# Three six-row products of a GNN gate block placed back to back on TensorE

## The edit

The product of the degree rows into `psR` moves from first to last of its four; the ones into `psI` and `psZ` follow right behind it, ahead of the `psN` product, and bring their waits for `npre_done` and `z_ready` with them. The number and the shapes of the products stay.

```diff
                 h = hT[v][:, :] if t == 0 else h1[:, cols(b)]
                 if g >= 1:
                     pe.wait_ge(r_ready, g)
-                pe.wait_ge(degl_in[d], (g // 3 + 1) * 32)
-                nc.tensor.matmul(psR[:, :], WB[t][:, r_], degl[d][:, :], start=True, stop=False)
                 if t == 0:
                     pe.wait_ge(hT_ready, b + 1)
                 else:
                     pe.wait_ge(updated, b + 1)
-                nc.tensor.matmul(psR[:, :], WH[t][:, 0:P], h, start=False, stop=False)
+                nc.tensor.matmul(psR[:, :], WH[t][:, 0:P], h, start=True, stop=False)
                 pe.wait_ge(scan_a, g + 1)
                 nc.tensor.matmul(psR[:, :], WA[t][:, r_], aT[v][:, :], start=False, stop=False)
                 pe.wait_ge(scanned, g + 1)
-                nc.tensor.matmul(psR[:, :], WD[t][:, r_], dhT[v][:, :], start=False, stop=True).then_inc(r_done, 1)
+                nc.tensor.matmul(psR[:, :], WD[t][:, r_], dhT[v][:, :], start=False, stop=False)
+                pe.wait_ge(degl_in[d], (g // 3 + 1) * 32)
+                nc.tensor.matmul(psR[:, :], WB[t][:, r_], degl[d][:, :], start=False, stop=True).then_inc(r_done, 1)
+                if g >= 1:
+                    pe.wait_ge(npre_done, g)
+                nc.tensor.matmul(psI[:, :], WB[t][:, n_], degl[d][:, :], start=True, stop=False)
+                if g >= 1:
+                    pe.wait_ge(z_ready, g)
+                nc.tensor.matmul(psZ[:, :], WB[t][:, z_], degl[d][:, :], start=True, stop=False)
                 if g >= 1:
                     pe.wait_ge(rh_done, g)
                 nc.tensor.matmul(psN[:, :], WH[t][:, 2 * P:3 * P], h, start=True, stop=True).then_inc(n_done, 1)
-                if g >= 1:
-                    pe.wait_ge(npre_done, g)
-                nc.tensor.matmul(psI[:, :], WB[t][:, n_], degl[d][:, :], start=True, stop=False)
                 nc.tensor.matmul(psI[:, :], WA[t][:, n_], aT[v][:, :], start=False, stop=False)
                 nc.tensor.matmul(psI[:, :], WD[t][:, n_], dhT[v][:, :], start=False, stop=True).then_inc(i_done, 1)
-                if g >= 1:
-                    pe.wait_ge(z_ready, g)
-                nc.tensor.matmul(psZ[:, :], WB[t][:, z_], degl[d][:, :], start=True, stop=False)
                 nc.tensor.matmul(psZ[:, :], WH[t][:, P:2 * P], h, start=False, stop=False)
```

## What the kernel has to compute

```python
deg = jax.ops.segment_sum(jnp.ones(edges.shape[0], h.dtype), dst, num_segments=n_nodes)
has_msg = (deg > 0)[:, None]
for t in range(2):
    m = jnp.concatenate([h[src], h[dst]], axis=-1) @ W_msg[t].T + b_msg[t]
    agg = jax.ops.segment_sum(m, dst, num_segments=n_nodes)
    gi = agg @ W_ih[t].T + b_ih[t]
    gh = h @ W_hh[t].T + b_hh[t]
    r = jax.nn.sigmoid(ir + hr)      # i*, h*: thirds of gi and gh
    z = jax.nn.sigmoid(iz + hz)
    n = jnp.tanh(inn + r * hn)
    h = jnp.where(has_msg, (1.0 - z) * n + z * h, h)
out = _layernorm(x + h)
```

## The kernel as it stood

| | |
|---|---|
| median of 3 runs | 1190.7 us |
| profiled execution, its own time / span | 1191.98 / 1190.2 us |
| busy over the span: PE, DVE, ACT, POOL | 1087.4, 895.3, 765.4, 788.8 us |
| 300 to 450 us (first round): PE, DVE, ACT busy of 150 us | 148.63, 131.86, 139.31 us; TensorE clock 1.00 |
| 700 to 900 us (second round): PE, DVE, ACT busy of 200 us | 200.00, 146.45, 106.74 us; TensorE clock 1.00 |
| DVE's waits with a known releaser, 300 to 450 us | ACT zz L699 7.5 us, ACT psV L742 4.4 us, ACT rn L704 1.2 us |
| PE's waits with a known releaser, whole span | DMA srcbuf 27.1 us in 2, DVE L834 25.9 us in 1, DVE aT 9.8 us in 1, DVE h L953 5.0 us in 1, ACT above L734 4.0 us in 8 |

### Its profile

How to read it: one execution, slowest core, us unless ns; L and a number is a source line. 1 busy time by engine, 2 the same in 40 slices (tenths; PEclk the granted TensorE clock), 3 DMA queues, 4 the chain that set the end, 5 groups by cost and what they waited for, 6 DMA issues and landing times.

```text
span 1190.2 us, 15486 instructions
## 1 busy us (share of the span) xinstructions
PE 1087.4 (91%) x3894; PEld 505.2 (42%) x3894; DVE 895.3 (75%) x2176; ACT 765.4 (64%) x1904; POOL 788.8 (66%) x791
## 2 busy tenths in 40 slices
PE   1699999999999999999908999999999999999990
PEld 1344444444444444444403444444444444444430
DVE  2688998888898898988933767677677777777762
ACT  0167689899898999989862455455545554554341
POOL 6776567666767677675017277777777777777735
PEclk9799999999999999999968999999999999999995
DMA  4579889999999999999844344444444444434310
GB/s 107 163 268 307 259 291 337 337 316 341 308 342 334 320 342 330 320 327 340 289 167 122 101 118 131 126 131 114 131 129 125 119 130 129 129 111 111 105 39 32
DMA packets 121671, 246.29 MB, mean 207 GB/s; under 512 B 27887, under 2 KB 52691, under 8 KB 121582
## 3 DMA queue, kind: packets, MB, share of 16 engines
q1 hardware_dynamic: 92206, 193.72, 47.3%
q0 software_dynamic: 25088, 49.87, 15.8%
q10 hardware_dynamic: 4288, 1.71, 0.6%
HBM read 143.84 MB, written 102.93 MB: 207 GB/s over the span
## 4 chain that ended last, share of the span: by engine, by line
PE 51%; DVE 18%; ACT 16%; issue 6%; DMA 5%; SPq 2%; POOL 1%; DVEq 0%; ACTq 0%; POOLq 0%
ACT lnbuf L720 9%; PE psR L545 5%; PE psI L556 5%; PE psZ L561 5%; PE psR L547 4%; PE psR L549 4%; PE psI L557 4%; PE psN L552 4%; PE psZ L562 4%; PE psZ L563 4%; DVE st L983 4%; DMA h_rows<-rows 3%; PE psV L590 2%; PE psS L519 2%; DVE aT L906 2%
## 5 line engine op out<-in xcount | busy, mean ns | idle before, releaser
L720 ACT ACTIVATE lnbuf<-lnbuf,small 128x128 f32<-128x128 f32 (+1 forms) x784 | 321.2, 487 | 4.2 <-DVE small L972 3.5
L439 POOL DMA_INDIRECT out_rows<-h,idx x196 | 215.6, 1100 | 92.6 <-issue 60.0
L407 POOL DMA_INDIRECT srcbuf<-h_rows,pos x196 | 189.6, 968 | 129.5 <-issue 121.3
L407 POOL DMA_INDIRECT srcbuf<-in_x,idx x188 | 187.7, 998 | 105.6 <-issue 54.9
L407 POOL DMA_INDIRECT dstbuf<-in_x,idx x188 | 178.9, 951 | 57.3 <-issue 55.8
L704 ACT ACTIVATE rn<-rn,bias 128x512 f32<-128x512 f32 x98 | 70.8, 722 | 136.5 <-DVE rn L935 136.4
L983 DVE BATCH_NORM_STATS2 st<-lnbuf 128x6 f32<-128x256 f32 x392 | 147.9, 418 | 1.3 <-DMA lnbuf<-in_x 1.2
L692 ACT ACTIVATE rn<-psR,bias 128x512 f32<-128x512 f32 x98 | 66.7, 681 | 120.2 <-PE psR L549 120.1
L949 DVE TENSOR_TENSOR dd<-zz,dd 128x512 f32<-128x512 f32 x98 | 67.7, 691 | 101.0 <-ACT zz L699 99.2
L906 DVE TENSOR_TENSOR_SCAN aT<-same,aT,psS 128x512 f32<-128x512 bf16 x96 | 122.2, 1273 | 3.1 <-PE psS L519 3.1
L699 ACT ACTIVATE zz<-psZ,bias 128x512 f32<-128x512 f32 x98 | 66.6, 680 | 83.7 <-PE psZ L563 83.4
(11 more groups left out here) (191 smaller groups left out, 1861.9 us busy)
## 6 DMA issues: line engine op xcount, KB each, us to landing
lnbuf<-in_x SPq DMA_DIRECT2D x97, 512.0 KB, 7.4
out_rows<-lnbuf SPq DMA_DIRECT2D x97, 512.0 KB, 6.9
same<-rows_d SPq DMA_DIRECT2D x98, 128.0 KB
h_rows<-srcbuf SPq DMA_DIRECT2D x49, 256.0 KB, 4.6
xd_spill<-dstbuf SPq DMA_DIRECT2D x49, 256.0 KB, 4.6
h_rows<-rows SPq DMA_DIRECT2D x49, 256.0 KB
deg_rep<-deg_d SPq DMA_DIRECT2D x49, 256.0 KB, 3.4
dstbuf<-xd_spill SPq DMA_DIRECT2D x49, 256.0 KB, 3.0
```

The source lines that it names most:

```text
L407: nc.gpsimd.indirect_dma_start(out=buf[:, tcol(t)], out_offset=None, in_=rows_of, in_offset=bass.IndirectOffsetOnAxis(ap=index(t), axis=0) ...
L439: nc.gpsimd.indirect_dma_start(out=out, out_offset=bass.IndirectOffsetOnAxis(ap=idx[:, 2, c:c + 1], axis=0), in_=h1[:, tcol(c)], in_offset ...
L720: last = nc.scalar.activation(lnbuf[s % LN_RING][0:n, r, :], lnbuf[s % LN_RING][0:n, r, :], ACT.Identity, bias=small[v][0:n, 4, c:c + 1], ...
```

## Forecast, written ahead of the run

TensorE alone was taken to bound the second round, ScalarE and VectorE to pace the first. 29 us from the second round, taken as 27, and almost nothing from the first gave 1164 us, range 1152 to 1174.

## Measured

The kernel now needs 2.8% less time.

| | before | after |
|---|---|---|
| median | 1190.73 us (1190.51 to 1191.04) | 1157.24 us (1156.05 to 1159.27, 4 runs) |
| ratio, 95% interval | | 0.9724 (0.9712 to 0.9736) |
| profiled execution's span | 1190.2 us | 1156.1 us |
| PE busy over the span | 1087.4 us | 1038.9 us |
| DVE, ACT, POOL busy | 895.3, 765.4, 788.8 us | 893.1, 764.3, 787.2 us |

The account below looks back on a forecast made before the run.

Parts of the forecast that it names:

- The price of the shape: Second round, TensorE: a lone six-row product costs 0.51 us, 0.30 of it for entering and leaving the shape; three back to back 0.93.
- two float32 products: TensorE, second round: the pair used as yardstick, 0.86 us from start to start undisturbed, 0.95 ahead of the six-row product.
- The second round: TensorE alone bounds it, busy 200.00 of 200 us; 0.60 us less a block over 49 blocks, 29 us.
- The shading: Second round: should entering be free but each row still take 0.32 us, the gain is 19 us; 27 taken as likely.
- The early waits: Second round: cost nothing, ScalarE idle nearly half the time. First round: TensorE stands still for the time saved, with 0.6 us slack.
- one wait of some 0.7 us: First round: the update row asks for z_ready at about 313.7, while the sigmoid of z ends at 314.38.
- The first round: Almost no gain expected: ScalarE and VectorE wait for each other, not for TensorE, and pace the round though TensorE is nearly full.
- The strongest way to the other side: Price stays with every product, nothing saved; first-round stalls up to 0.9 us a block, 44 us, so 1235 us; slower 0.04.

## Looking back

### Why the prediction was right, and which terms were too small

The main cause of the 33.5 us: a product of six contraction rows between products of 128 rows costs TensorE 0.51 us, of which 0.21 is its streaming. Put back to back, three of them cost 0.95 us and not 1.53. A block fell by 0.60 us, from 10.84 to 10.24, and in the second round, where TensorE is busy 200 of 200 us, it goes straight into the time: 48 blocks took 28.6 us less.

**The price of the shape.** The prediction took 0.30 us as the price for entering and leaving the six-row shape, from distances between starts, and forecast 0.93 us for the cluster. Right; measured 0.95, and a block went from 10.84 to 10.24 us. (Its "two float32 products" are the two recorded instructions of one product; the sum holds all the same.) With only two of the three together the block took 10.54 and the kernel 1173.25 us. With zeros filled in up to 128 rows, in the old order and the same bf16, the price vanished wholly (0.21 us a product, 9.94 us a block). So rows are what counts, and neither the type nor the count of products. Not every change of rows costs, though: in the kernel before, f16 products of 68 and of 128 rows (129 columns) take turns in the search and start 0.05 to 0.06 us apart throughout. Between 6 and 68 rows nothing was measured. The weight loads show the price at work: a six-row load behind 128 rows, and a 128-row load behind six rows, start only at their own product (805.80 and 805.81 us in the changed kernel, and 806.55 both), while a load of the same number of rows lies 0.2 to 0.43 us ahead of it. The Trainium skill ("TensorE: Matmul & The Clock Gate", Step-by-step: what each phase is for) says that weight loads are pulled ahead of running products when row groups don't conflict or the spare weight buffer can take them; the trace agrees for loads of like shape. The Trainium skill ("TensorEngine Tiling (Array Packing)", Key Properties) says "Changing tiling mode (not just tile) drains the TensorE"; 0.30 us a visit, and none inside a cluster, would agree with that, but no run shows that six rows are another mode. Whether the price is a drain or only the unhidden load, no run here separates.

**The second round.** The prediction had 29 us for it, then shaded this to 27 for the chance that each product would still take 0.32 us. The shading was needless: 28.6 us.

**The early waits.** The prediction said that the wait for the sigmoid of z, moved ahead of the candidate's product, would cost nothing in the second round and would eat up TensorE's saving in the first without making it longer. Right in its outcome: with this wait left where it was and only two products together, the first round's 42 blocks took 465.2 us against 466.0. The way there was in part another. The prediction read one wait of some 0.7 us; in the changed kernel TensorE stood still for 18.5 us in 21 waits, the longest 2.3 us, and a part of its saving went into four stretches in which its granted clock fell to 0.50, which the prediction did not have. All of it lay in time that TensorE had to spare.

**The first round.** The prediction expected almost nothing there, since ScalarE and VectorE waited for each other from 300 to 450 us and not for TensorE, though TensorE was 99% busy. Right for its steady part, 0.7 us in 42 blocks. With half of the plain rows' norm left out the same change of order was worth 57.9 us instead of 33.5, since the first round then went at TensorE's pace in both orders. A busy share of 99% was no proof that TensorE set the pace; the waits of the other engines told that it did not.

**What was left out of the sum.** The predicted gain of 26.7 us is 6.8 short of the measured 33.5 (1164 forecast, 1157.24 measured). The step that failed is "in the first round I expect almost nothing", taken for the whole round from waits of 300 to 450 us. Its opening goes in part at TensorE's pace: ScalarE's waits from 60 to 134 us in the kernel before, which the prediction did not use, hold two entries for TensorE's gate products (total us, times, longest us).

```profile
ACT rn L692 <- PE psR L549: 4.4, 5, 2.1
ACT zz L699 <- PE psZ L563: 3.3, 2, 1.6
```

By the sigmoid of z of block 6 the changed order was 3.5 us ahead. Of these, 1.6 stood already at the first block's sigmoid of z. The cluster's share of that is 0.60 us; the other 1.0 is about what the clock is worth, which came up from 0.50 earlier than before (0.94 on the mean from 50 to 55 us, against 0.71; 5 x 0.23 = 1.15 us of full speed). This was luck of the profiled execution, as far as is known: in the order before with half of the norm left out it stood at 0.92 there, and the first sigmoid of z came at 58.69 us, against 59.65 in the kernel before and 58.03 in the changed one. The six blocks after it gave 1.9 us. The other terms are 1.2 us between the rounds, which no run ties to the order (this stretch took 43.77 us before, 42.56 after, and 42.28 in the order before with half of the norm), 0.7 in the steady part of the first round, 0.1 at the end, and 1.6 of the shading above. They make up the 7.1 us by which the profiled spans (34.1 us apart) exceed the forecast 27; the medians lie 0.6 us closer together.

The strongest way to the other side, a price with every product even back to back, did not happen: the products inside the cluster start 0.22 us apart.

### What to carry to other kernels

Look at distances between starts on TensorE around every product with few contraction rows. Where it stands alone among full ones, put such products together, or fill them up with zero rows: with bf16 at 512 columns a product of 128 rows took the same 0.21 us of streaming, and filling up freed 0.90 us a block without a single moved wait, against 0.60 for the cluster. Here the whole kernel gained no more by it, 1160.7 us against 1157.2, since gathered rows came too late for the faster pace. Then ask, stage by stage, who waits for TensorE: a full engine that nobody waits for gives nothing back. Before counting on more, look for the engine next in line; by the traces it was GpSimd here, whose transfers need about 10.3 us a block or more, and with 128 rows the blocks went from 9.94 to 10.58 us half way through the round.

### What the runs showed of the hardware that was not expected

After a short stop TensorE's clock can fall to half. In the changed kernel a block of the first round had a wait of 1.22 us for the sigmoid of z, right behind the six-row products, and the float32 pairs behind it took 1.54 and 1.71 us from start to start instead of 0.86 (timeline of TensorE):

```profile
299.38 1.75 PE L558 MATMUL psN<-hT,WH 128*128 128x512 f32 x2
300.92 1.91 PE L559 MATMUL psI<-aT,WA 128*128 128x512 f32 x2
302.63 1.29 PE L560 MATMUL psI<-dhT,WD 128*128 128x512 f32 x2
303.75 1.02 PE L561 MATMUL psZ<-hT,WH 128*128 128x512 f32 x2
```

The granted clock around it, by stretches of 2 us (the third number from the end):

```profile
298.00:300.00 2.00, 0.94 (x2) 0.39 (x3) 1.73 (x9) 2.00 (x6) 1.39 (x3) 0.94 1.00 406
300.00:302.00 2.00, 2.00 (x4) 0.90 (x3) 1.86 (x7) 1.76 (x5) 1.70 (x2) 0.50 0.75 277
302.00:304.00 2.00, 2.00 (x4) 0.83 (x4) 2.00 (x3) 2.00 (x5) 1.39 (x3) 0.71 1.02 309
304.00:306.00 2.00, 2.00 (x6) 0.86 (x5) 2.00 (x5) 2.00 (x6) 1.70 (x2) 1.00 0.82 211
```

It fell from 1.00 (2.4 GHz) to 0.50 (1.2 GHz) behind a stretch in which TensorE was busy for 0.94 of 2 us, and came back some 3 us later. There were four such stretches in the first round of this kernel, from 230, 300, 422 and 556 us on; the first lasted some 8 us. Before the change the clock stood at 1.00 from 100 to 590 us, and so it did with only two products together. But the stop does not decide it alone. The longest wait of all, 2.32 us, was followed by pairs at the full pace (0.96 and 0.86 us from start to start):

```profile
130.49 0.39 PE L555 MATMUL psZ<-degl,WB 6*128 6x512 bf16 x1 [2.32 <-ACT zz L699]
130.81 1.12 PE L558 MATMUL psN<-hT,WH 128*128 128x512 f32 x2
131.77 1.02 PE L559 MATMUL psI<-aT,WA 128*128 128x512 f32 x2
132.63 1.02 PE L560 MATMUL psI<-dhT,WD 128*128 128x512 f32 x2
```

What makes the difference is open. In this kernel the slow pairs cost no time, since the round was not TensorE's. Where slack is thin, a reorder that trades busy time for waiting could lose more than the wait; no run here shows that case.
